# One block for edge preparation and the first node stage, and softmax weights read from PSUM, in a four-layer graph network

## What was changed

The edge preparation is cut into functions and issued inside the node stage's block: `start_*` before the node work, `bounds_*` before the node products are evacuated, `slots_*` behind them. The row-offset arithmetic (`offsets_v`) goes to the head of VectorE's work in the edge block. Buffers and PSUM banks are moved so that both parts fit. In the edge block ScalarE writes a copy `EW` of a chunk's weights to PSUM, once VectorE has released the scratch bank, and `weigh` reads its weights there instead of from the ring in SBUF.

```diff
         def node_stage(tag, prods, ..., start=False):
             with nc.Block() as block:
+                if start:
+                    @block.gpsimd
+                    def _(g):
+                        start_pool(g)
                 @block.sync
                 def _(sp):
+                    if start:
+                        start_sp(sp)
                     if prep_sp:
                         prep_sp(sp, s_wd)
+                    if start:
+                        edges_sp(sp)
                     if table_sp:
...
+                    if start:
+                        slots_sp(sp)
                 @block.vector
                 def _(v):
                     do = Chain(v, s_c)
+                    if start:
+                        start_v(v, do)
                     if norm:
-                        norm_stats_v(v, do, s_var, s_std, have=have)
+                        norm_stats_v(v, do, s_var, s_std, have=start)
...
                     v.nop().then_inc(s_w, 1)
+                    if start:
+                        bounds_v(v, do)
                     for q, tiles in enumerate(QUADS):
...
                     evacuate(v, "v", len(QUADS) - 1)
+                    if start:
+                        slots_v(v, do)
...
                 @block.scalar
                 def _(a):
+                    if start:
+                        start_act(a)
...
                 @block.tensor
                 def _(pe):
+                    if start:
+                        start_pe(pe)
...
+                        if start and q == 1:
+                            bounds_pe(pe)
                         if q:
                             pe.wait_ge(s_htc, q)
                             products(q - 1)
                     pe.wait_ge(s_htc, len(QUADS))
                     products(len(QUADS) - 1)
+                    if start:
+                        slots_pe(pe)
```

```diff
+            EW = ps[:, SCR, 0:RB0 * H].rearrange("p (s h) -> p s h", h=H)
...
                             a.activation(E_b[c % 2], E_b[c % 2], ACT.Exp).then_inc(s_e1, 1)
                             a.wait_ge(s_e1, 2 * c + 2)
+                            a.wait_ge(s_scr, c + 1)
+                            a.activation(EW, E_b[c % 2][:, :, 0:H], ACT.Copy).then_inc(s_ew, 1)
                             for j in range(GC0):
...
                         pe.wait_ge(s_oh, m + 1)
                         pe.wait_ge(s_wt, m + 1)
+                        pe.wait_ge(s_wc, m + 1)
...
                     def weigh(m):
                         rows = ring_b[m % NR0]
                         vq = rows[:, :, 0:D].rearrange("p k (h c) -> p k h c", c=C)
-                        v.wait_ge(s_wc, m + 1)
-                        v.tensor_tensor(vq, vq, bc(rows[:, :, D:D + H].unsqueeze(3), [P, G, H, C]), ALU.mult).then_inc(s_wt, 1)
+                        j = m % GC0
+                        if j == 0:
+                            v.wait_ge(s_ew, m // GC0 + 1)
+                        v.tensor_tensor(vq, vq, bc(EW[:, j * G:(j + 1) * G, :].unsqueeze(3), [P, G, H, C]), ALU.mult).then_inc(s_wt, 1)
...
+                    offsets_v(v, do)
                     first_slots()
                     first_chains()
...
                             weights(c)
                             rank_sums(c)
+                            v.nop().then_inc(s_scr, 1)
```

More of the change, by code:

```diff
@@ L202, in build @@
         te0, te = A1[:, 4136:4136 + NB0], A1[:, 4152:4152 + NB]
[L203 to L207, removed]
+        te0_i, te_i = SMI[:, 224:224 + NB0], SMI[:, 208:208 + NB]
+        rows1 = [A3[0:1, NS0 * k:NS0 * (k + 1)] for k in range(4)]
+        base1 = A3[0:1, 2000:2000 + NS0 // G]
+        CODE = A4[:, 2328:2328 + NB0 * P].rearrange("p (b e) -> p b e", b=NB0)
+        CODEB = A4[:, 3864:3864 + NB0 * P // 2].bitcast(BF16).rearrange("p (b e) -> p b e", b=NB0)
         R0f = A3[:, 0:NB0 * 384].rearrange("p (b q e) -> p b q e", b=NB0, q=3)
@@ L214, in build @@
         stats = SM[:, 0:NT * 6].rearrange("p (t w) -> p t w", t=NT)
-        s_pad, s_tab, s_dst, s_c = sem("s_pad"), sem("s_tab"), sem("s_dst"), sem("s_c")
+        s_pad, s_tab, s_dst = sem("s_pad"), sem("s_tab"), sem("s_dst")
         s_io, s_id, s_lc, s_ps, s_pj, s_G, s_te, s_R0, s_R3, s_row, s_tr, s_dd, s_x = (
             sem(f"s_{n}") for n in ("io", "id", "lc", "ps", "pj", "G", "te", "R0", "R3", "row", "tr", "dd", "x"))
[L220 to L264, removed]
-                for b in range(NB0):
[L266 to L321, removed]
-                do(v.tensor_scalar(below, Growf, thr, None, ALU.is_lt))
-                do(v.tensor_reduce(cj, below, AX, ALU.add))
-                do(v.scalar_tensor_tensor(F, pj, float(EC), cj, ALU.mult, ALU.add))
-                v.tensor_scalar(diagA, ident[:, :], F, None, ALU.mult).then_inc(s_lc, 1)
-                v.wait_ge(s_ps, 2)
-                do(v.tensor_copy(FV[:, 1:T0 + 1], ps[:, 6, 0:T0]))
-                do(v.tensor_copy(FV[:, 101:101 + NT], ps[:, 6, 96:96 + NT]))
-                do(v.tensor_copy(Fi, FV))
-                do(v.tensor_scalar(Fi, Fi, 7, None, ALU.arith_shift_right))
-                do(v.tensor_copy(af, Fi))
-                do(v.tensor_scalar(lf, FV, -1.0, None, ALU.add))
-                do(v.tensor_copy(Li, lf))
-                do(v.tensor_scalar(Li, Li, 7, None, ALU.arith_shift_right))
-                do(v.tensor_copy(lf, Li))
-                do(v.tensor_tensor(nn[:, 0:127], lf[:, 1:128], af[:, 0:127], ALU.subtract))
-                do(v.tensor_scalar(nn[:, 0:127], nn[:, 0:127], 1.0, 1.0, ALU.add, ALU.max))
-                for o, n in ((0, T0), (100, NT)):
-                    ins = v.tensor_tensor_scan(Oc[:, o:o + n], ones[:, 0:n], nn[:, o:o + n], 0.0, ALU.mult, ALU.add)
-                do(ins)
-                for o, n in ((0, T0), (100, NT)):
-                    do(v.tensor_tensor(dl_[:, o:o + n], nn[:, o:o + n], Oc[:, o:o + n], ALU.subtract))
-                    do(v.tensor_tensor(dl_[:, o:o + n], dl_[:, o:o + n], af[:, o:o + n], ALU.add))
-                def slots(o, n, nb, s, tile, tile_c, width, tw, t_edge, t_int):
-                    tj = TJ[:, 0:nb * n].rearrange("p (b j) -> p b j", b=nb)
-                    do(v.tensor_tensor(tj, bc(Oc[:, o:o + n].unsqueeze(1), [P, nb, n]), bc(s.unsqueeze(2), [P, nb, n]), ALU.is_le))
-                    do(v.tensor_reduce(tile, tj, AX, ALU.add))
-                    do(v.tensor_tensor(tj, bc(iota_row[:, 0:n].unsqueeze(1), [P, nb, n]), bc(tile.unsqueeze(2), [P, nb, n]),
-                                       ALU.is_equal))
-                    do(v.tensor_tensor(tj, tj, bc(dl_[:, o:o + n].unsqueeze(1), [P, nb, n]), ALU.mult))
-                    do(v.tensor_reduce(t_edge, tj, AX, ALU.add))
-                    do(v.tensor_tensor(t_edge, t_edge, s, ALU.add))
-                    do(v.tensor_scalar(t_edge, t_edge, float(ET - 1), 0.0, ALU.min, ALU.max))
-                    v.tensor_copy(t_int, t_edge).then_inc(s_te, 1)
-                    do(v.tensor_scalar(tw, tile, float(width), None, ALU.mult))
-                    do(v.tensor_scalar(tile_c, tile, float(n - 1), None, ALU.min))
-                slots(0, T0, NB0, sval0, tnc0, tnc0, TB, tn42, te0, te0_i)
-                slots(100, NT, NB, sval, tnc, tnc, P, tn128, te, te_i)
-                do(v.tensor_scalar(first_p, sval0[:, 0:1], 0.0, None, ALU.is_equal))
-                v.wait_ge(s_x, 32)
-                for t in range(NT):
-                    ins = v.bn_stats(stats[:, t, :], x[:, t, :])
-                do(ins)
-                v.wait_ge(s_R0, 16 * NB0)
-                do(v.tensor_copy(R0f[0:RW0], R0[0:RW0, :, 0:3, :]))
-                dstf, srcf, t3f = (R0f[0:RW0, :, q, :] for q in range(3))
-                do(v.scalar_tensor_tensor(I0f[0:RW0], t3f, float(NP), srcf, ALU.mult, ALU.add))
-                do(v.tensor_tensor(DL0[0:RW0], dstf, bc(tn42[0:RW0].unsqueeze(2), [RW0, NB0, P]), ALU.subtract))
-                do(v.scalar_tensor_tensor(CODE[0:RW0], DL0[0:RW0], float(NREL), t3f, ALU.mult, ALU.add))
-                do(v.tensor_copy(CODEB[0:RB0], CODE[0:RB0]))
-                v.nop().then_inc(s_row, 1)
-                do(v.tensor_scalar(SEAM[0:RW0], DL0[0:RW0, :, 0], float(NREL), rel_p[0:RW0], ALU.mult, ALU.add))
-                do(v.tensor_scalar(SEAM[0:RW0], SEAM[0:RW0], 5.0, first_p[0:RW0], ALU.add, ALU.mult))
-                do(v.tensor_scalar(SEAM[0:RW0], SEAM[0:RW0], -5.0, None, ALU.add))
-                v.wait_ge(s_tr, 1)
-                do(v.tensor_copy(i0, ps[:, 0, 0:NS0]))
-                do(v.tensor_copy(codeT, ps[:, 1, 0:NS0]))
-                tnr, rel, off, stp = rows1
-                do(v.tensor_copy(tnr, ps[0:1, 2, 0:NS0]))
-                do(v.tensor_scalar(tnI0, tnr, float(LW0), None, ALU.mult))
-                do(v.tensor_scalar(base1, tnr.rearrange("a (g k) -> a g k", k=G)[:, :, 0], float(T0 - WIN), None, ALU.min))
-                do(v.tensor_scalar(baseI0[:, 0:NS0 // G], base1, float(AW), None, ALU.mult))
```

(184 more changed lines are left out.)

## The program it belongs to

```python
h = jnp.maximum(_layernorm(x), 0.0)
x = x + L0(h)                 # relational attention, 3 relations, 4 heads of 32
x = x + L1(norm_relu(x))      # relational convolution, 5 ratings
x = x + L2(norm_relu(x))      # degree-normalised convolution
x = x + L3(norm_relu(x))      # two transformer convolutions

# L0, for each relation r (every node also has a self edge):
h_r = (x @ W[r]).reshape(N, HEADS, HEAD_DIM)
a_s = einsum('nhc,hc->nh', h_r, att_src[r]); a_d = einsum('nhc,hc->nh', h_r, att_dst[r])
score = where(mask, leaky_relu(a_s[src] + a_d[dst], 0.2), NEG)
ex = exp(score - segment_max(score, dst)[dst])
alpha = ex / segment_sum(ex, dst)[dst]
rel_out = segment_sum(alpha[:, :, None] * h_r[src], dst)
out = out + softmax(rel_w)[r] * (rel_out + bias[r])
```

## Where the time went without the edit

| | |
|---|---|
| time, median of 3 | 3326.21 us |
| profiled execution: time, span | 3327.93 us, 3326.1 us |
| VectorE / ScalarE / GpSimd busy | 1828.4 / 1569.8 / 2075.0 us |
| TensorE matmul busy, granted clock (mean) | 1747.5 us, 0.728 |
| layer 0 gathers (line 721), 465 | 468.0 us, 1006 ns each |
| one such gather with no weighing multiply beside it (at 345.81 us) | 0.94 us |
| 0 to 100 us: VectorE busy in each 20 us | 8.02, 14.80, 9.85, 12.48, 10.81 |
| 100 to 120 us: VectorE busy, DMA share | 8.34 us, 0.92 |

### Profiler output for the unedited kernel

How to read it: one execution, slowest core, us unless ns; L and a number is a source line. 1 busy time by engine, 2 the same in 40 slices (tenths; PEclk the granted TensorE clock), 3 DMA queues, 4 the chain that set the end, 5 groups by cost and what they waited for, 6 DMA issues and landing times. The chain is left out here.

```text
span 3326.1 us, 36087 instructions
## 1 busy us (share of the span) xinstructions
PE 1747.5 (53%) x9674; PEld 1449.9 (44%) x9674; DVE 1828.4 (55%) x4829; ACT 1569.8 (47%) x3049; POOL 2075.0 (62%) x2157
## 2 busy tenths in 40 slices
PE   1255666765566666633333335346656553456554
PEld 1154565655344444423333334335545433346443
DVE  5767687868587777731111115244655642555646
ACT  1154664652399888710000002356667613657655
POOL 2566777770077777747777771777777037777760
PEclk9666766667788888866565657678778866778787
DMA  3532333332322222211121132444444034444430
GB/s 88 109 86 66 78 82 73 85 78 60 107 60 53 54 53 53 54 49 53 53 52 53 52 49 79 133 128 131 129 130 127 15 109 133 129 126 134 129 110 20
DMA packets 176188, 279.84 MB, mean 84 GB/s; under 512 B 52270, under 2 KB 105767, under 8 KB 176001
## 3 DMA queue, kind: packets, MB, share of 16 engines
q0 software_dynamic: 82784, 199.15, 23.3%
q1 hardware_dynamic: 92379, 76.79, 8.7%
q10 hardware_dynamic: 838, 1.60, 0.2%
HBM read 253.00 MB, written 25.19 MB: 84 GB/s over the span
## 5 line engine op out<-in xcount | busy, mean ns | idle before, releaser
L1345 POOL DMA_INDIRECT A<-tab,A x832 | 789.5, 949 | 458.9 <-issue 252.9
L1553 POOL DMA_INDIRECT A<-tab,i x832 | 796.0, 957 | 446.8 <-issue 253.0
L1378 PE MATMUL ps<-A 128*128 128x128 f32 x1664 | 346.8, 393 | 516.1 <-DMA A<-tab,A 510.9
L721 POOL DMA_INDIRECT A<-tab,A x465 | 468.0, 1006 | 221.3 <-issue 138.6
L1378 PEld LDWEIGHTS ps<-A 128*128 128x128 f32 x1664 | 320.2, 295 | 551.7 <-issue 551.7
L1686 DVE TENSOR_TENSOR A<-A,ps 128x1024 f32<-128x1024 f32 x104 | 126.9, 1220 | 482.7 <-DMA A<-tab,i 472.1
L1623 PE MATMUL ps<-A 128*128 x1664 | 277.2, 336 | 153.8 <-ACT A L1573 153.1
L1641 PE MATMUL ps<-A 128*128 128x132 f32 x1664 | 285.0, 340 | 132.7 <-ACT A L1590 110.0
L1641 PEld LDWEIGHTS ps<-A 128*128 128x128 f32 x1664 | 262.6, 244 | 176.0 <-issue 175.6
L1623 PEld LDWEIGHTS ps<-A 128*128 128x128 f32 x1664 | 263.6, 249 | 166.9 <-issue 164.1
L1400 DVE TENSOR_SCALAR A<-iota_row,A 128x128 f32<-128x128 f32 x416 | 88.6, 299 | 432.7 <-PE ps L1378 419.9
(11 more groups left out here) (421 smaller groups left out, 3320.2 us busy)
## 6 DMA issues: line engine op xcount, KB each, us to landing
A<-dl_dram SPq DMA_DIRECT2D x104, 256.0 KB
A<-tab,A POOLq DMA_INDIRECT x1297, 2.5
hid<-dl_dram SPq DMA_DIRECT2D x59, 256.0 KB, 3.4
A<-tab,i POOLq DMA_INDIRECT x832, 2.8
tab<-A SPq DMA_DIRECT2D x5, 768.0 KB, 8.4
A<-tab SPq DMA_DIRECT2D x9, 384.0 KB, 6.4
tab<-A SPq DMA_DIRECT2D x2, 1536.0 KB, 5.9
tab<-A SPq DMA_DIRECT2D x5, 512.0 KB, 7.1
```

Of the source, the lines that this page charges most:

```text
L721: g.indirect_dma_start(out=ring_b[n % NR0][:, k, 0:WA0], out_offset=None, in_=tab0, in_offset=bass.IndirectOffsetOnAxis(ap=i0[:, s:s + 1], ...
L1345: g.indirect_dma_start(out=rows_b[n % 4][:, k, :], out_offset=None, in_=table, in_offset=bass.IndirectOffsetOnAxis(ap=idx[:, s:s + 1], axis=0)
L1378: last = pe.matmul(psf[:, ds(tiles[k], P)], oh_b[n % 2][:, k * P:(k + 1) * P], rows_b[n % 4][:, k, :], start=False, stop=False, skip_group ...
L1553: g.indirect_dma_start(out=rows_b[n % NROW][:, k, :], out_offset=None, in_=tab3, in_offset=bass.IndirectOffsetOnAxis(ap=i3[:, s:s + 1], ax ...
```

## A guess before measuring

VectorE's serial chain was taken to bound the start up to 111.45 us, then GpSimd's pace layer 0, VectorE close behind; 27.5 us from covered waits plus 8 us from PSUM made 35.5 us: 3291 us, range 3279 to 3305.

## On the chip

Faster: a run takes 0.75% less time than it did.

The kernel after takes 3302.98 us (median of 4 runs, 3301.05 to 3307.26) against 3327.09 us for the kernel before in the same comparison: ratio 0.9925, 95% interval 0.9911 to 0.9939, so 24 us faster. 3291 us was forecast, with a range of 3279 to 3305: the median lies 2 us inside the slow end, and one of the four runs (3307.26 us) beyond it. The profiled execution of after has a span of 3299.3 us, 26.8 us less than the 3326.1 us of before.

What follows compares the result with a forecast made beforehand.

Steps and rivals of the forecast that it cites:

- absorbed before the first sums: Layer 0's start: all 27.5 us count, since GpSimd's ring is full before the first sums and the layer hangs on VectorE.
- 27.5 for the waits: VectorE up to 111.45 us: 34.0 us of idle waits covered, less 4.5 us for x and 2 at the block's end.
- 8 for the PSUM operand: Layer 0's gathers: net gain of 8 us from reading weights in PSUM, as VectorE is close behind and waits for copies.
- the four waits: VectorE before 111.45 us: gathered destinations 6.55, edge rows 11.19, weights 4.00, table stores and block's end 12.22 us, nearly all covered.
- the row offsets: Row-offset arithmetic on VectorE, about 4.8 us: only moves behind the block, ahead of the first slots, neither gained nor lost.
- 4.5 us for x: Merged block's start: new VectorE wait of about 4.5 us, as the statistics come before the gathered destinations.
- 2 us for the block's end: Merged block's end: some 2 us of VectorE waiting stay there.
- The claim: Layer 0: gathers take 1.34 instead of 0.94 us beside a multiply with both operands in SBUF; PSUM removes most of it.
- the ceiling: Layer 0's gathers: at most 23 us gained, about 0.4 us of stretching for each of 59 groups.
- The feared cost: Layer 0, VectorE: waits at every chunk for ScalarE's copy, perhaps 0.5 us for each of 12.
- The forecast's way to a slower kernel: Merge saves nothing, copies stall 12 chunks over a microsecond each, multiply as slow as before: about 3340 us; slower 0.02.

## Afterwards

### Why the prediction was right, and where its terms were mis-sized

**The main cause is the order in the merged block.** The kernel became 24 us faster, and about 20 us of it arise before the edge block of layer 0. Before, VectorE idled 11.19 us for the gathered edge rows and 12.22 us for the table stores and the end of the node stage. Now the node products stand ahead of the edge rows' cast, and work on the edge slots runs while the tables are stored. The first wait is zero and the second 3.23 us. VectorE comes to the first slot work of the edge block at 91.42 us instead of 111.45 us (89.1 to 91.4 us in three merged kernels with this order, 109.2 and 111.5 us in two with separate blocks). With the merge alone, the multiply reading from SBUF again, the kernel took 3305.34 us against 3324.49 us. With the merge and the PSUM copy kept but the old order inside the one block, it took 3323.96 us, with waits of 16.00 and 10.19 us back: the merge's gain is gone.

Little of the 20 us was absorbed before the first sums, as was said: GpSimd filled its ring of buffers and then waited for the first sums (11.9 us, against 8.55 us before), and its next gather came 19.4 us earlier. From there to the last gather, the gather stage, the lead grew by 7.8 us, and from the last gather to the last sums it shrank by 2.0 us: 19.4 + 7.8 - 2.0 = 25.2 us at the end of layer 0.

The forecast gain was 35.5 us (27.5 for the waits, 8 for the PSUM operand), the measured one 24 to 25 us. The mechanisms were right and both terms were too large, so the time came out 2 us inside the slow end of the range.

**Right: which waits go.** It was said that the four waits (34.0 us) would be nearly all covered by work of the other part, and that the row offsets would only move. The casts behind the two gathers have no wait now, the one for the weights is at most 0.56 us, and the offsets take 4.9 us at the head of the edge block (86.54 to 91.42).

**Mis-sized: what the new waits take back.** The sum put 4.5 us for x and 2 us for the block's end against the 34.0 us, which gave 27.5 us; the trace has 20.0 us. The wait for x was 8.36 us (3.9 more) and the block's end 3.23 us (1.2 more). ScalarE's square root was left out of the sum: VectorE waits 1.69 us for it instead of 0.35 us, as its table load of 1.28 us, which used to run before the input was ready, now starts with it. The rest, about 1 us, is in the waits for the first node products (1.23 and 2.14 us, against 0.43, 0.70 and 1.42 us before). With the edge-table copies held back until x had landed, the wait for x was 6.76 us, in one execution: these copies explain only 1.0 to 1.6 us of it. x's last packet ended at 15.2 to 15.9 us in the merged kernels, and at 12.4 to 13.2 us in the two with separate blocks, which load no weights beside it. So the loads that the merge moves forward delay x by some 2 to 3.5 us. The other part of the miss is x's own transfer: VectorE was free for x at 8.0 us and 4.5 us of waiting end at 12.5 us, while even in the kernel before x's last packet ended at 13.2 us.

**Right: why the PSUM operand helps.** The claim was that gathers are stretched by the weighing multiply while both its operands are in SBUF, and that reading the weights from PSUM ends that. In the gather stage of the kernel before, 27 gathers began 0.05 to 1.10 us after the start of a multiply of 1.22 us. Every one of them ended 2.04 to 2.05 us after that start, and together they took 12.6 us more than the undisturbed 0.945 us each. With the operand in PSUM 35 gathers began there, and none was longer. The stage took 519.6 us before, 519.6 us with the merge alone and 519.4 us with the same copy and the same waits in SBUF; it took 511.8 us after, 511.9 us with the PSUM copy alone and 511.7 us with the old order in one block. Three against three, nearly 8 us apart, by the operand's place. (The run with x ahead of the edge table, also with the PSUM operand, had 513.1 us.) TensorE's speed is not the cause: at a granted clock of 0.69 and 323 us of matmuls each, the copy in SBUF has 519.4 us and the old order with the copy in PSUM 511.7 us; at 0.67 and 332 to 334 us of matmuls the kernel before has 519.6 us and the run with x first 513.1 us. The multiply itself is no faster, 1.22 us either way. The Trainium skill, SBUF — State Buffer, section "SBUF: two separate sides", says that VectorE and GpSimd share one pair of SBUF ports as an exclusive lock, held by whichever starts first for its whole instruction, and that a VectorE instruction with two SBUF inputs takes it against a GpSimd instruction that reads SBUF. The trace agrees: the stretch comes and goes with the second input, and the gathers held are those that began at least 0.08 us behind the multiply's start; each ended about 0.82 us behind the multiply's end.

**Mis-sized: what the PSUM operand is worth.** Up to 23 us was named as the ceiling, 0.4 us for each of 59 multiplies. The price was near (12.6 us over 27 gathers are 0.47 us each), the count was not: only 27 of the 50 multiplies in this stage had a gather begin inside them. Other gathers took back some: what they had over 0.945 us each grew from 4.5 to 8.9 us, many of them beside the scans and beside the operations on two SBUF tensors of the function `rank`. In the stage itself the gain was the 8 us forecast (7.8: 5.8 us of GpSimd's busy time, 2.0 us of its idle time), a net that fits although its terms did not. But 8 us was forecast for the whole kernel, and there it was less. From the last gather to the last sums, where the gathers no longer set the pace, the time grew from 48.4 to 50.4 us. With the PSUM copy alone it grew to 53.1 us, so that both stretches together took 565.0 us instead of 568.0 us, and the kernel was only 0.1% faster (3322.39 us against 3324.49 us, 0.3 to 6.3 us by its interval). Why this last part grows is not settled. The feared cost, 0.5 us for each of ScalarE's 12 copies, was smaller: over the layer VectorE's idle time ahead of the multiplies rose from 16.1 to 17.4 us.

**The forecast's way to a slower kernel**, about 3340 us, had a merge that saves nothing and a stall of over a microsecond at the copy of every chunk. Neither occurred: VectorE waited for the copy at 3 of 12 chunks, 3.4 us in all. The first half does describe what was measured with one block in the old order: merged, and nothing saved.

### What to carry to other kernels

Merging two stages pays by what is ordered behind each transfer, not by the boundary that disappears: list the waits that the merge covers, then look for the new ones that the moved work meets, such as the first load, which now shares the DMA engines with loads that the merge brought forward, or a function's table load. Where GpSimd issues gathers at the limit of a stage, look at which VectorE instructions beside them read two SBUF tensors, and count the gathers that begin inside one, not the instructions; an operand in PSUM can be worth more to the other engine than to VectorE. A gain at the pacing engine counts only as far as the engine just behind it lets it through to the end.

### What the runs showed that was not expected

- The stretch of a gather is set by when it begins. It ended 2.04 to 2.05 us after the start of the multiply whether it began 0.08 us behind that start (1.97 us long, the longest) or 1.09 us behind it (0.95 us). In the run with the copy in SBUF one that began 0.14 us behind it took 1.90 us, one 0.70 us behind it 1.35 us. A gather that began together with the multiply, within 0.01 us, took 0.94 to 0.95 us. So the cost depends on how the two streams fall against each other, and a few gathers of 1.34 us say little about the sum.
- The gather stage repeats very closely: 519.4 to 519.6 us in the three kernels with the operand in SBUF, 511.7 to 513.1 us in the four with it in PSUM, though whole executions of one kernel differ by several microseconds. Medians hardly tell the merge alone from the merge with a copy in SBUF (3305.34 and 3308.09 us on the same chip, intervals overlapping); the stage says that they are alike (519.6 and 519.4 us) and sets both apart from the kernels with the operand in PSUM.
